# Moving the Newton chain of the layer norms and the last steps of the routing from VectorE to GpSimd

## What was changed

In the rounds of the pipeline, VectorE only aggregates the statistics (`gather`); GpSimd runs the chain (`newton`) between its second and third scatter, in 16 instructions, since it takes one operation where VectorE took a fused one. The seed is computed from the negated half of the variance in one instruction in place of two. After its key and value split, GpSimd also does the last two products of the routing weights (`finish_weights`) and the slots' product, three halving sums in place of one reduction, and the conversion (`finish_slots`). The filling of the pipeline and the last rounds keep these on VectorE.

```diff
-LN_STEPS = 1 + 3 + 9 + 1
+LN_STEPS = 2 + 12 + 2
...
+        def newton(eng, m, n, c, fused):
...
+            after(eng, ln_gathered, m.value(1, 1))
+            settle()
+            apart(eng, passed)
+            step(eng.tensor_scalar(var, mv[:, :, 1], EPS, -0.5, ALU.add, ALU.mult))
+            yield
+            settle()
+
+            if n:
+                after(eng, xn_ready, n.value(NT))
+            if c:
+                after(eng, x2n_ready, c.value(NT))
+            apart(eng, passed)
+            step(eng.tensor_scalar(rstd.bitcast(I32), var.bitcast(I32), -0.5, float(RSQRT_SEED - (1 << 30) - (1 << 22)), ALU.mult, ALU.add))
+            for _ in range(3):
+                yield
+                settle()
+                step(eng.tensor_tensor(tmp, rstd, rstd, ALU.mult))
+                yield
+                settle()
+                step(eng.tensor_tensor(tmp, tmp, var, ALU.mult))
+                yield
+                settle()
+                if fused:
+                    step(eng.scalar_tensor_tensor(rstd, tmp, 1.5, rstd, ALU.add, ALU.mult), 2)
+                else:
+                    step(eng.tensor_tensor(tmp, tmp, ln_const[:, 0, cols], ALU.add))
+                    yield
+                    settle()
+                    step(eng.tensor_tensor(rstd, tmp, rstd, ALU.mult))
+            yield
+            settle()
+            if fused:
+                step(eng.scalar_tensor_tensor(bias, mv[:, :, 0], -1.0, rstd, ALU.mult, ALU.mult), 2)
+            else:
+                step(eng.tensor_tensor(tmp, mv[:, :, 0], rstd, ALU.mult))
+                yield
+                settle()
+                step(eng.tensor_tensor(bias, tmp, ln_const[:, 1, cols], ALU.mult))
...
-            def statistics(m, n, c):
...
+            def gather(m, n, c):
 
                 if n:
                     after(dve, x_summed, n.value(1, 1))
                 if c:
                     after(dve, x2_summed, c.value(1, 1))
+                after(dve, ln, m.value(LN_STEPS))
                 apart(dve, passed)
-                for at in range(2 * NT)[cols]:
+                for at in range(2 * NT)[ln_cols(n, c)]:
                     ins = dve.bn_aggr(ln_mv[:, at, :], ln_stats[:, at, :])
+                ins.then_inc(ln_gathered, 1)
...
@@ route_top (VectorE), before the shift
+                after(dve, cw_ready, r.value(1))
+                after(dve, slots_ready, r.value(1))
+                apart(dve, passed)
@@ combine_weights (VectorE), after the reciprocal
+                if not whole:
+                    return
@@ body (VectorE), unit 4
-                             (m, lambda j: start(statistics(j, n, c)))],
+                             (m, lambda j: gather(j, n, c))],
@@ GpSimd
+            def finish_weights(r, par):
+
+                after(pool, route_w, r.value(3, 2))
+                apart(pool, passed)
+                pool.tensor_tensor(weight[:], both16[:], wide(prob_inv[:]), ALU.mult).then_inc(route_w, 1)
+                after(pool, route_w, r.value(3, 3))
+                apart(pool, passed)
+                pool.tensor_tensor(rows[:, par, :, D:D + E], weight[:], expl[:], ALU.mult).then_inc(cw_ready, 1)
+
+            def finish_slots(r, par):
+
+                after(pool, route_s, r.value(4, 2))
+                apart(pool, passed)
+                pool.tensor_tensor(slot_of[:], pick[:], slot[:].unsqueeze(2).broadcast_to([P, NT, 2, E]), ALU.mult).then_inc(route_s, 1)
...
+                pool.tensor_tensor(slot_of[:, :, :, 0:4], slot_of[:, :, :, 0:4], slot_of[:, :, :, 4:8], ALU.add).then_inc(route_s, 1)
...
+                pool.tensor_tensor(slot_of[:, :, :, 0:2], slot_of[:, :, :, 0:2], slot_of[:, :, :, 2:4], ALU.add).then_inc(slots_halved, 1)
...
+                pool.tensor_tensor(slot_f[:], slot_of[:, :, :, 0], slot_of[:, :, :, 1], ALU.add).then_inc(slots_halved, 1)
...
+                pool.tensor_copy(slot_u[:, par, :, :], slot_f[:]).then_inc(slots_ready, 1)
@@ body (GpSimd)
                 if a:
                     split_kv(a, a.plus % 2)
+                if z:
+                    finish_weights(z, z.plus % 2)
+                    finish_slots(z, z.plus % 2)
                 if r:
                     make_rows(r, rows_at(r))
                 if n:
                     split_cx(n)
...
+                m = n or (c and c + 3)
                 if z:
-                    scatter(z, z.plus % 2, 2)
+                    scatter(z, z.plus % 2, 2, range(NT))
+                if b and m:
+                    for _ in newton(pool, m, n, c, False):
+                        pass
+                if z:
+                    scatter(z, z.plus % 2, 2, range(NT, 2 * NT))
```

More of the change, by code:

```diff
@@ L142, in build @@
         ln_tmp = sb("ln_tmp", [P, 2 * NT])
+        ln_const = sb("ln_const", [P, 2, 2 * NT])
         ln_rstd = sb("ln_rstd", [P, 2 * NT])
@@ L279, in build @@
         ln = sem("ln")
+        ln_gathered = sem("ln_gathered")
+        ln_set = sem("ln_set")
         x2n_ready = sem("x2n_ready")
@@ L286, in build @@
         route_s = sem("route_s")
+        slots_halved = sem("slots_halved")
         ones_set = sem("ones_set")
@@ L412, in of_act, with ln_cols, step, settle @@
             return len([w for w in LOW_ON_ACT if w <= u])
+        def ln_cols(n, c):
+            return slice(0 if n else NT, 2 * NT if c else NT)
+        def newton(eng, m, n, c, fused):
+            cols = ln_cols(n, c)
+            var, tmp, rstd, bias, mv = ln_var[:, cols], ln_tmp[:, cols], ln_rstd[:, cols], ln_bias[:, cols], ln_mv[:, cols, :]
+            done = 0
+            def step(ins, of=1):
+                nonlocal done
+                ins.then_inc(ln, of)
+                done += of
+            def settle():
+                after(eng, ln, m.value(LN_STEPS, done))
+            after(eng, ln_gathered, m.value(1, 1))
[35 more added lines that the diff above has]
+                step(eng.tensor_tensor(bias, tmp, ln_const[:, 1, cols], ALU.mult))
+            assert done == LN_STEPS
         def pieces_at(e, j, s):
@@ L1037, in prepare @@
                 dve.wait_ge(bias_ready, 1)
+                dve.wait_ge(ln_set, 2)
             def prepare_first(n0):
@@ L1088, in statistics @@
                     after(dve, x2_summed, c.value(1, 1))
+                after(dve, ln, m.value(LN_STEPS))
                 apart(dve, passed)
-                for at in range(2 * NT)[cols]:
+                for at in range(2 * NT)[ln_cols(n, c)]:
                     ins = dve.bn_aggr(ln_mv[:, at, :], ln_stats[:, at, :])
-                step(ins)
+                ins.then_inc(ln_gathered, 1)
+            def statistics(m, n, c):
+                gather(m, n, c)
                 yield
[L1095 to L1121, removed]
+                yield from newton(dve, m, n, c, True)
             def low_x(j):
@@ L1234, in route_top, with combine_weights @@
                 dve.tensor_tensor(both16[:], pick[:, :, 0, :], pick[:, :, 1, :], ALU.add).then_inc(both_ready, 1)
-            def combine_weights(r, par):
+            def combine_weights(r, par, whole=False):
                 after(dve, expl_ready, r.value(1, 1))
@@ L1259, in combine_weights, with take_slots @@
                 dve.tensor_tensor(rows[:, par, :, D:D + E], weight[:], expl[:], ALU.mult).then_inc(cw_ready, 1)
-            def take_slots(r, par):
+            def take_slots(r, par, whole=False):
                 after(dve, ranks_made, r.value(1, 1))
+                after(dve, slots_ready, r.value(1))
+                apart(dve, passed)
                 done = 0
@@ L1374, in filling @@
                 for k, _ in enumerate(statistics(n, n, None)):
-                    if k == LN_STEPS // 2:
+                    if k == 7:
                         low_q(a, a.plus % 2)
@@ L1465, in last_rounds @@
                 high_rows(r, rows_at(r))
-                weights, slots = combine_weights(z, z.plus % 2), take_slots(z, z.plus % 2)
+                weights, slots = combine_weights(z, z.plus % 2, True), take_slots(z, z.plus % 2, True)
                 next(weights)
@@ L1477, in last_rounds @@
                 sum_x(c, 1, x2, x2_ready, 1, x2_summed)
-                weights, slots = combine_weights(r, rows_at(r)), take_slots(r, rows_at(r))
+                weights, slots = combine_weights(r, rows_at(r), True), take_slots(r, rows_at(r), True)
                 for k, _ in enumerate(statistics(c + 3, None, c)):
@@ L1494, in last_rounds @@
                 finish(1, 0, y_first, tok_first, 0)
-                run(combine_weights(c, rows_at(c)), take_slots(c, rows_at(c)))
+                run(combine_weights(c, rows_at(c), True), take_slots(c, rows_at(c), True))
                 keep_tail(1)
@@ L1551, in _ @@
             pool.memset(ones16[:], 1.0).then_inc(const_ready, 1)
+            pool.memset(ln_const[:, 0], 1.5).then_inc(ln_set, 1)
+            pool.memset(ln_const[:, 1], -1.0).then_inc(ln_set, 1)
```

(16 more changed lines are left out.)

## The program it belongs to

```python
x = x + xattn(layernorm(x), ctx, ctx, w_q, b_q, w_k, b_k, w_v, b_v, w_o, b_o)   # 16 heads of 16
x = x + ffn(layernorm(x), router_w, gate_w, up_w, down_w)

def layernorm(x, eps=1e-05):
    m = mean(x); v = var(x)
    return (x - m) / sqrt(v + eps)

def ffn(x):                                   # 8 experts, 256 -> 1024 -> 256
    probs = softmax(x @ router_w)
    top_w, top_i = top_k(probs, 2)
    cw = zeros(tokens, 8); cw[token, top_i] = top_w
    out = 0
    for e in range(8):
        h = silu(x @ gate_w[e]) * (x @ up_w[e])
        out = out + cw[:, e] * (h @ down_w[e])
    return out
```

## Baseline

| | |
|---|---|
| median of 3 runs | 916.89 us (915.6 to 923.21) |
| profiled execution, its own time | 919.69 us |
| its span in the profile | 917.8 us |
| granted TensorE clock, mean | 0.978 |
| busy: TensorE, VectorE, ScalarE, GpSimd | 851.0, 600.4, 479.6, 298.1 us |
| length of the round from 239.30 to 259.36 us | 20.06 us |

### Profiler output for the unedited kernel

The page is one execution under the profiler, slowest core; times in us unless marked ns, Lnnn a source line. Parts: engine busy times, 40 slices in busy tenths (PEclk is TensorE's granted clock), DMA queues, the critical chain, the costliest instruction groups (busy, mean ns, idle before and its releaser), DMA issues.

```text
span 917.8 us, 31885 instructions
## 1 busy us (share of the span) xinstructions
PE 851.0 (93%) x11936; PEld 775.7 (85%) x11936; DVE 600.4 (65%) x1932; ACT 479.6 (52%) x900; POOL 298.1 (32%) x427
## 2 busy tenths in 40 slices
PE   5899998999988988699999999999999999999995
PEld 3777777777777778589999999999999999999995
DVE  7788788888887776367466448546655647544542
ACT  5777777878776776245244325334434425332331
POOL 4798343434444335242221122222112222221112
PEclk9999999999998889899999999999999999999999
DMA  6212222222222253596256236324624632223221
GB/s 217 80 46 57 89 79 65 69 77 67 79 85 66 83 142 104 93 194 166 35 104 128 35 59 137 71 29 101 126 35 80 152 59 34 31 30 36 35 35 18
DMA packets 109875, 74.03 MB, mean 81 GB/s; under 512 B 66444, under 2 KB 99802, under 8 KB 109818
## 3 DMA queue, kind: packets, MB, share of 16 engines
q1 hardware_dynamic: 83898, 36.09, 16.7%
q0 software_dynamic: 13536, 19.85, 12.4%
q10 hardware_dynamic: 12384, 17.35, 7.2%
HBM read 36.27 MB, written 26.80 MB: 69 GB/s over the span
## 4 chain that ended last, share of the span: by engine, by line
PE 59%; issue 3%; DVE 2%; ACT 2%; DMA 1%; POOL 1%; SPq 0%; DVEq 0%; another core or an unknown queue 0%; ACTq 0%; POOLq 0%
PE bank L564 13%; PE bank L566 13%; PE bank L565 13%; PE bank L759 6%; PE bank L760 6%; PE bank L761 6%; DMA raw_tail<-expert_rows 1%; PE bank L640 1%; PE bank L633 1%; ACT pt_hi L878 1%; DVE e_lo L1296 0%; DMA expert_rows<-rows,slot_u 0%; DVE h_full L1432 0%; ACT probs L872 0%; ACT h_hi L947 0%
## 5 line engine op out<-in xcount | busy, mean ns | idle before, releaser
L564 PE MATMUL bank<-xg,e_hi 128*128 128x128 f16 x2176 | 374.8, 220 | 5.3 <-issue 3.3
L566 PE MATMUL bank<-xg,e_lo 128*128 128x128 f16 x2176 | 374.6, 220 | 1.2 <-issue 1.2
L565 PE MATMUL bank<-xg,e_hi 128*128 128x128 f16 x2176 | 374.7, 220 | 0.0
L1665 POOL DMA_INDIRECT out<-y_sb,tok_row x67 | 108.2, 1614 | 427.8 <-DVE y_sb L1427 406.1
L564 PEld LDWEIGHTS bank<-xg,e_hi 128*128 128x128 f16 x2176 | 214.1, 98 | 6.7 <-DVE xg L1407 3.0
L565 PEld LDWEIGHTS bank<-xg,e_hi 128*128 128x128 f16 x2176 | 214.0, 98 | 3.2 <-issue 1.7
L566 PEld LDWEIGHTS bank<-xg,e_lo 128*128 128x128 f16 x2176 | 214.1, 98 | 0.6 <-issue 0.6
L942 ACT ACTIVATE g_act<-bank 128x512 f32<-128x512 f32 x136 | 81.2, 597 | 224.0 <-PE bank L566 206.3
L1432 DVE SCALAR_TENSOR_TENSOR h_full<-bank,g_act 128x512 f32<-128x512 f32 x136 | 94.0, 691 | 122.7 <-ACT g_act L942 121.9
L759 PE MATMUL bank<-e_hi,h_hi 128*128 128x256 f16 x544 | 148.6, 273 | 3.7 <-DVE h_lo L1438 3.1
L760 PE MATMUL bank<-e_lo,h_hi 128*128 128x256 f16 x544 | 148.7, 273 | 2.1 <-issue 2.1
(11 more groups left out here) (184 smaller groups left out, 1683.3 us busy)
## 6 DMA issues: line engine op xcount, KB each, us to landing
e_stage<-in_gate_w ACTq DMA_DIRECT2D x24, 256.0 KB
e_stage<-in_up_w ACTq DMA_DIRECT2D x22, 256.0 KB
e_stage<-in_down_w ACTq DMA_DIRECT2D x20, 256.0 KB
expert_rows<-pads SPq DMA_DIRECT2D x8, 530.0 KB
xin<-in_x SPq DMA_DIRECT2D x16, 256.0 KB, 2.8
xres<-in_x SPq DMA_DIRECT2D x16, 256.0 KB
out<-x SPq DMA_DIRECT2D x16, 256.0 KB
k_diag<-k_parts SPq DMA_DIRECT2D x124, 9.6 KB
```

Of the source, the lines that this page charges most:

```text
L564: pe.matmul(dst, a_hi(c), b_hi(c), start=c == 0, stop=False)
L565: pe.matmul(dst, a_hi(c), b_lo(c), start=False, stop=False)
L566: mm = pe.matmul(dst, a_lo(c), b_hi(c), start=False, stop=ends and c == chunks - 1)
L1665: pool.indirect_dma_start(out, bass.IndirectOffsetOnAxis(tok_from[:], 0), y_from[:], None, compute_op=ALU.add).then_inc(added, 16)
```

## A guess before measuring

It took the relay between engines in the rounds, TensorE busiest, as the bound: 0.45 us less wait for the shift over some 15 rounds, 7 us in all, giving 910 us, 8 times in 10 between 899 and 922 us.

## On the chip

Run time went up by 1.9%.

| | before | after |
|---|---|---|
| median, runs of both on the same chips | 917.32 us (913.53 to 923.21) | 934.06 us (931.82 to 939.34) |
| ratio, 95% interval | | 1.0186 [1.0155, 1.0216] |
| profiled execution, its own time; span | 919.69; 917.8 us | 937.0; 935.1 us |
| granted TensorE clock, mean | 0.978 | 0.962 |
| busy: VectorE, GpSimd | 600.4, 298.1 us | 573.0, 370.6 us |

The kernel became 1.9% slower, 16.7 us by the medians. VectorE lost 27.4 us of busy time and GpSimd gained 72.5 us.

A forecast was written before the change was run, and what follows sets the result against it.

The forecast's parts named there:

- 7 us of relief of VectorE: Rounds over the batches: TensorE waits less for the scores' shift, 0.45 us a round over some 15 rounds, 0.7%.
- One round stood for all sixteen: GpSimd in the rounds: 4.8 us idle before the rows; last scatters end near 261, as the next key split begins.
- The chain's length on GpSimd: GpSimd after the second scatter: 4.8 us at about 0.3 us an instruction, ending near 258.6, about 2.7 us before ScalarE's norm.
- The worth of VectorE's relief: 13 Newton and 5 routing steps leave VectorE each round; TensorE's shift wait, 0.7 us a round, shrinks by 0.45 us.
- That the chain costs nothing in the later rounds: GpSimd in a round: chain ends before the norm needs it, last two scatters near 261, just as the key split begins.
- The routing's steps fit into the idle time: GpSimd before the rows: 7 added routing steps fit into 4.8 us of idle time a round.
- The way named as the strongest to a slower time: GpSimd's chain at 0.6 us an instruction ends at 263.4; norm 2 us late, 15 us lost; slower by over 1%: 0.16.

## Looking back

### Why the prediction was wrong

The prediction was 910 us, 8 times in 10 between 899 and 922 us: 7 us of relief of VectorE, and nothing for the work on GpSimd. The kernel took 934 us.

The main cause: in three early rounds GpSimd had no time left. There it splits the first expert's weights, 15.3 us a round without a gap, and before the change it went straight from that to the key split. A chain of 4.4 us put ahead of the weight split, behind a wait of 2.44 us for VectorE's statistics, made the keys of one batch 7.2 us late, and the chains in the next two rounds, with the routing's steps, the rows of another; TensorE stood for 8.1 us and for 7.2 us. With the chain on GpSimd in those three rounds alone the kernel took 935.94 us, a ratio of 1.0168 to the kernel before, against 1.0186 for the whole change. With the change everywhere but the chain there it took 924.84 us, 1.0044.

Point by point:

- **One round stood for all sixteen. This step failed.** The prediction read from one later round that GpSimd has room (4.8 us before the rows, and the last scatters ending just as the next key split begins), took it for every round, and so put the cost on GpSimd at nothing. Before the change the rounds behind a weight split show no idle time before the key split (at 44.29, 62.30 and 83.00 us). The first four rounds became 19.3 us longer. Of that 14.7 us are more waits of TensorE for the keys and the rows, and 4.1 us more busy time for the same products, at a granted clock that fell there from 0.96 to 0.86 as a mean (the levels are 1.2 and 2.4 GHz); the first score after the 8.1 us wait took 0.42 us, where it had taken 0.29.
- **The chain's length on GpSimd was right.** It was put at 16 steps of 0.3 us, 4.8 us; in a later round it took 4.62 us, and left 2.2 us before the norm, where 2.7 were forecast. That the slack held is in part luck: the chain began 16.6 us into the round, where 14.5 were forecast, and the norm began later too. The Trainium skill, "GPSIMD Engine Reference", section "Engine selection", says to do elementwise work on VectorE, as GpSimd is about twice as slow with two inputs. The trace agrees in the direction: a product of 128 x 4 took 0.20 us on GpSimd and 0.17 us on VectorE, as means.
- **The worth of VectorE's relief came near in size, but not in the way that was named.** The prediction gave 7 us for 18 instructions a round, as a shorter wait of TensorE for the shift of the scores. Leaving out nine of them on VectorE, with nothing moved, gave 0.44% (interval 0.20 to 0.68), about 4 us. But TensorE's wait for the shift did not fall by it (8.0 us before and 8.4 without the nine, over the eleven later rounds), and the middle round in length stayed at 20.3 us. By which way the 4 us come is not shown, so that the size fits is at least in part luck.
- **That the chain costs nothing in the later rounds failed too.** With the full chain on GpSimd there (and on VectorE in the three split rounds) the eleven later rounds took 224.0 us, where they had taken 223.2 before; with its twelve Newton instructions left out on GpSimd they took 216.2 us (924.84 and 914.79 us in all). So the twelve cost 7.8 us, as much as was gained without them. The prediction saw the last scatters end where the next key split begins, and took that as fitting. With the full chain they fall across the start of the next round, and GpSimd has no idle time left ahead of the key split (3.3 us with the short chain), though it still stands idle for some 2.5 us a round ahead of the routing's sums and of the rows. TensorE's wait for the shift did fall with the change, from 8.2 to 1.3 us between 100 and 330 us, but its wait for ScalarE's high half rose from 3.9 to 9.4 us, and the rounds did not get shorter. No other engine's wait in these rounds has GpSimd as its releaser.
- **What a later round's length goes with was not in the prediction.** With the short chain five of the eleven rounds took 18.8 to 19.0 us, and in each of them ScalarE's copies of TensorE's products started at most 0.26 us late in all (from when the product has ended and ScalarE is free, where over 0.1 us); in five others such late starts add up to 1.4 to 2.0 us, and these took 20.3 to 21.2 us, no less than before. Less its late starts a round took 18.7 to 18.9 us in 7 of the 11 rounds before, in 8 of 11 without the nine instructions on VectorE and in 9 of 11 with the short chain. So in these traces the relief of VectorE itself is not to be seen in a regular round; the short chain's gain lies in the rounds without a late start. What makes them late is not shown. The order with all four scatters ahead of the chain was meant to tell and did not, as the norm then waited for the chain and the kernel took 938.93 us.
- **The routing's steps fit into the idle time only in the later rounds.** In the first round that routes, they stand behind the last weight split and ahead of the rows, and with the routing alone moved TensorE waited 2.2 us there. That kernel took 921.67 us, 1.0026 [0.9998, 1.0054]; a cost is likely but not shown.
- **The way named as the strongest to a slower time was another.** It had steps of 0.6 us and a late norm, 932 us. The steps took 0.28 us and the norm was not late; that its time came near is chance.
- **GpSimd's work did not slow VectorE's shift.** The Trainium skill, "Perfetto Trace Analysis", section "Optimizing Scalar/DVE Operations", warns that the two share an SBUF read port, so that moving work between them might not help. The trace agrees in two places only: two of VectorE's sixteen copies of the rows, from SBUF to SBUF, took 0.74 and 0.75 us, where all had taken 0.40 to 0.43 before, and both ran beside a product of the weight split on GpSimd. The shift, of which one input lies in PSUM, took 472 ns before and 473 ns after as a mean.

### What to carry to other kernels

Before work is moved to an engine that looks idle (32% busy here), read its list in every kind of round, the filling ones too: one stretch without a gap is enough to lose more than all other rounds can give back. Look also at where the move puts the transfers that the taking engine issues, and at what waits there. Measure a relief by leaving the work out once, and the move by itself, and see in the trace whether the wait that was to fall did fall: here the kernel became 4 us faster with half of the steps left out, and that wait stayed as it was; with the work moved the wait fell, and the rounds stayed as long.

### What the runs showed of the hardware that was not expected

Products of TensorE reached ScalarE late while GpSimd was issuing indirect DMAs. Read is how long ScalarE's copy of the rest still waited after the product that subtracts the high half had ended and ScalarE had come free, in the cases in which ScalarE stood idle for 0.2 us or more ahead of it. In the kernels before and after, from 100 to 345 us, it was 0.03 or 0.04 us in 65 of 66 cases in which no scatter was being issued from 0.3 us ahead of the product's end to the copy (the other was 0.15 us). With a scatter being issued there it was 0.5 to 1.5 us in 19 of 25 cases, and 0.03 or 0.04 us in the other six, so a scatter under way is not enough by itself. Two cases in a run of the changed kernel with the chain on VectorE in the three rounds of the weight split, without a scatter and with one (timeline of all engines; start, length):

```profile
285.32 0.41 PE L707 MATMUL bank<-pt_hi,minus 77*77 77x512 f16 x1 [0.37 <-ACT pt_hi L945]
...
285.76 0.59 ACT L972 ACTIVATE pt_lo<-bank 77x512 f16<-77x512 f32 x1 [0.50 <-PE bank L707]
```

```profile
289.02 0.98 POOL L1714 DMA_INDIRECT expert_rows<-rows,slot_u  x1 [0.30 <-issue]
...
289.32 0.41 PE L707 MATMUL bank<-pt_hi,minus 77*77 77x512 f16 x1
...
290.78 0.26 DVE L1210 RECIPROCAL inv_sum<-bank 128x16 f32<-128x16 f32 x1 [0.77 <-remote]
290.81 0.59 ACT L972 ACTIVATE pt_lo<-bank 77x512 f16<-77x512 f32 x1 [0.56 <-PE bank L707]
```

In the first the copy starts 0.03 us after the product's end. In the second it starts 1.08 us after it (289.73 to 290.81), of which ScalarE stood idle for 0.56 us, and VectorE, idle for 0.77 us, starts its reciprocal at the same time. Before the change the late releases came in the second half of a round; with the full chain one of them came at the start of the next round, where the attention's result waits for it. With the short chain the last two scatters were issued 16.8 and 18.1 us into the round for eight rounds running, and a late release near the round's end came in every second of them only. That the scatter makes the release late, and that this is what costs the later rounds their gain, fits these rows but was not isolated by a run.
